# Wider fp32 products and fewer unread products in a recurrent attention stage

### What does this kernel compute?

```python
def step(h, x_t):                                   # 256 times, in order
    hid = jnp.broadcast_to(h[:, None, :], (Bn, Sn, Hn))
    combined = jnp.concatenate([hid, enc_hiddens], axis=2)
    score = jnp.tanh(jnp.einsum('bsk,kh->bsh', combined, W_att))
    score = jnp.einsum('bsh,h->bs', score, V_att[:, 0])
    attn = jax.nn.softmax(score, axis=-1)
    context = jnp.einsum('bs,bsh->bh', attn, enc_hiddens)
    inp = jnp.concatenate([x_t, context], axis=1)
    gz, gr, gh = jnp.split(inp @ Wi + b, 3, axis=1)
    rz, rr, rh = jnp.split(h @ Uh, 3, axis=1)
    z, r = jax.nn.sigmoid(gz + rz), jax.nn.sigmoid(gr + rr)
    hh = jnp.tanh(gh + r * rh)
    h_new = z * h + (1.0 - z) * hh
    return (h_new, h_new)
```

### Which lines change?

Six fp32 products of a step get a moving operand in which the 8 columns are repeated eight times (a broadcast on reading), so that they stream 64 columns and write 64 columns of their bank. Readers still take the first 8. Of the unread products, one of two with 448 columns and the one with 320 columns between the halves of the scores are taken out.

```diff
+                def eight_times(cols):
+                    return cols.unsqueeze(1).to_broadcast([P, B, B])
...
                     def input_part(gate, bank, s):
-                        pe.matmul(psum[:, bank, 0:B], cst["ident"][:], gx(gate, s), start=True, stop=False)
+                        pe.matmul(psum[:, bank, 0:B * B], cst["ident"][:], eight_times(gx(gate, s)), start=True, stop=False)
...
-                            pe.matmul(psum[:, 0, 0:B], wa_half[:], zh[:], start=True, stop=False)
+                            pe.matmul(psum[:, 0, 0:B * B], wa_half[:], eight_times(zh[:]), start=True, stop=False)
...
-                        pe.matmul(psum[:, 7, 0:B], uh[:, 2, :], hs, start=True, stop=True)\
+                        pe.matmul(psum[:, 7, 0:B * B], uh[:, 2, :], eight_times(hs), start=True, stop=True)\
                           .then_inc(sig["state_products_ready"], 1)
-                        pe.matmul(psum[:, 5, 0:B], uh[:, 1, :], hs, start=False, stop=False)
-                        pe.matmul(psum[:, 4, 0:B], uh[:, 0, :], hs, start=False, stop=False)
-                        keep_busy(3, 448, 2)
+                        pe.matmul(psum[:, 5, 0:B * B], uh[:, 1, :], eight_times(hs), start=False, stop=False)
+                        pe.matmul(psum[:, 4, 0:B * B], uh[:, 0, :], eight_times(hs), start=False, stop=False)
+                        keep_busy(3, 448)
                         for i in range(2):
                             pe.wait_ge(sig["tanh_ready"], 2 * s + i + 1)
                             for p in range(PAIRS):
                                 last = pe.matmul(psum[32 * p:32 * p + 32, 1, 0:C], vneg[:, i, :], th[:, i, p, :],
                                                  start=i == 0, stop=i == 1)
-                            if i == 0:
-                                keep_busy(3, 320)
                         last.then_inc(sig["scores_ready"], 1)
```

### Where does the old version spend its time?

How to read it: one execution, slowest core, us unless ns; L and a number is a source line. 1 busy time by engine, 2 the same in 40 slices (tenths; PEclk the granted TensorE clock), 3 DMA queues, 4 the chain that set the end, 5 groups by cost and what they waited for, 6 DMA issues and landing times. The chain is left out here.

```text
span 5723.7 us, 114464 instructions
## 1 busy us (share of the span) xinstructions
PE 4830.9 (84%) x46091; PEld 3112.9 (54%) x46383; DVE 2904.1 (51%) x9766; ACT 2083.3 (36%) x4120; POOL 574.5 (10%) x1302
## 2 busy tenths in 40 slices
PE   4489999999999997488988988889869897788784
PEld 3256666666666665355555555555534574565563
DVE  5634444444444444276776676767636423334343
ACT  2223222222222222166666666665634332222121
POOL 3300000000000001211111111111110000000000
PEclk6689988899989997699999999999979998888796
DMA  0010000000000001200000000000010001000000
GB/s 24 3 36 2 2 2 2 2 2 2 2 2 2 2 2 41 61 9 4 9 4 9 4 9 4 4 6 1 1 38 1 1 1 42 1 1 1 1 1 9
DMA packets 32296, 49.52 MB, mean 9 GB/s; under 512 B 8244, under 2 KB 23638, under 8 KB 31136
## 3 DMA queue, kind: packets, MB, share of 16 engines
q1 hardware_dynamic: 28448, 38.27, 2.1%
q10 hardware_dynamic: 2304, 2.11, 0.1%
q0 software_dynamic: 1024, 1.78, 0.1%
HBM read 37.72 MB, written 4.19 MB: 7 GB/s over the span
## 5 line engine op out<-in xcount | busy, mean ns | idle before, releaser
L1157 PE MATMUL psum<-g_still,ident_bf 128*128 128x512 bf16 (+6 forms) x3128 | 951.1, 352 | 76.5 <-issue 74.5
L2286 DVE TENSOR_REDUCE l_m<-psum 128x2 bf16<-128x512 f32 x768 | 504.1, 692 | 156.2 <-PE psum L1891 154.1
L1157 PEld LDWEIGHTS psum<-g_still,ident_bf 128*128 128x128 bf16 x3388 | 411.2, 139 | 145.9 <-issue 87.8
L2162 ACT ACTIVATE l_probs<-psum,l_mcol 128x1024 f32<-128x1024 f32 x384 | 406.3, 1109 | 163.3 <-PE psum L1929 163.3
L1891 PE MATMUL psum<-l_kb,l_qmb 32*128 32x256 bf16 x1536 | 297.0, 274 | 55.1 <-DVE l_m L2286 51.2
L1237 ACT ACTIVATE g_th<-g_pre 128x256 f32<-128x256 f32 x512 | 191.7, 417 | 353.2 <-DVE g_pre L1270 353.2
L1929 PE MATMUL psum<-l_qm,l_keys 32*128 32x256 f32 x3072 | 269.3, 424 | 13.3 <-issue 13.3
L1270 DVE TENSOR_TENSOR g_pre<-g_encp,psum 128x256 f32<-128x256 f32 x512 | 192.8, 418 | 172.3 <-PE psum L1188 123.5
L2173 ACT COPY l_heads_out<-psum 128x256 f32<-128x256 f32 (+1 forms) x292 | 130.0, 445 | 373.5 <-PE psum L1955 190.0
L1955 PE MATMUL psum<-l_probs,l_v 128*32 128x256 f32 x3072 | 224.3, 413 | 46.6 <-DVE l_o L2326 29.1
L2286 DVE TENSOR_REDUCE l_cm<-psum 128x4 bf16<-128x256 f32 x400 | 166.1, 428 | 180.0 <-PE psum L1891 179.8
(11 more groups left out here) (565 smaller groups left out, 10043.9 us busy)
## 6 DMA issues: line engine op xcount, KB each, us to landing
s_w<-in_S_w SPq DMA_DIRECT2D x16, 256.0 KB, 5.3
f_w<-in_F_w SPq DMA_DIRECT2D x2, 2048.0 KB, 10.6
l_wf<-in_L_W SPq DMA_DIRECT2D x6, 576.0 KB, 3.7
l_w<-in_L_W SPq DMA_DIRECT2D x1, 3072.0 KB, 10.8
l_nw<-in_L_nw SPq DMA_DIRECT2D x1, 2304.0 KB, 7.9
l_wc<-in_L_W SPq DMA_DIRECT2D x6, 384.0 KB, 3.0
h_w<-in_H_W ACTq DMA_DIRECT2D x16, 129.0 KB, 3.0
h_w<-in_H_W SPq DMA_DIRECT2D x16, 129.0 KB, 3.0
```

The costliest lines, as they stand in the source:

```text
L1157: pe.matmul(psum[:, bank, 0:cols], cst["ident_bf"][:], still[:, 0:cols], start=True, stop=True)
L2162: act.activation(probs[:, u % 2, chunk, :].rearrange("p (g n) -> p g n", g=GROUP), psum[:, 0:GROUP, S * chunk:S * chunk + S], ACT.Exp, bia ...
L2286: dve.tensor_reduce(place, psum[:, c.bank(("max", u, g)), 0:x.tiles * x.width] .rearrange("p (t k) -> p t k", t=x.tiles), AX.X, ALU.min)\
```

### How long did it take before?

| what | value |
|---|---|
| time, median of 3 runs | 5717.27 us (5701.21 to 5719.45) |
| the profiled execution: own time, span | 5725.5 us, 5723.7 us |
| TensorE products, weight loads, share of the span | 84%, 54% |
| VectorE, ScalarE, GpSimd | 51%, 36%, 10% |
| granted clock over the span, as a share of full speed | 0.882 |
| unread products (L1157), whole program | 951.1 us busy, 3128 of them |
| starts of the product of L1209 in three steps | 1000.46, 1006.78, 1014.45 us |

### What was predicted before the run?

The prediction took TensorE, between part and the score minimum, to bound each of 256 recurrent steps. From 5717 us it took 46 us for the full-clock step and 36 us for fewer falls: 5635 us, range 5560 to 5720.

### What happened to the run time?

Change in run time: -3.7%.

The kernel with the change takes 5502.4 us (median of 4 runs, 5487.26 to 5505.64) against 5713.9 us of the kernel before in the same comparison: a ratio of 0.963, 95% interval 0.960 to 0.965. That is 211 us less. The profiled execution went from a span of 5723.7 to 5485.5 us, and 222 of these 238 us lie in the recurrent stage.

What follows compares the result with a forecast made beforehand.

Steps and rivals of the forecast that it cites:

- scores that no longer wait for unread products: Recurrent step: second half of the scores starts near 1005.5 instead of 1005.77, 0.25 us less a step, 64 us in all.
- a fifth fewer falls, about 36 us: Recurrent stage: with small products streaming more columns, TensorE drops to its lower clock a fifth less often, about 36 us.
- 180 us of the stage as lost in falls: Recurrent stage: 7.03 us a step against 6.32 at full clock, so about 180 us are lost.
- The one fall that had been read: Recurrent stage, 1011.14 to 1013.46: clock at 0.52, right after the small products, making a step 7.67 us.
- The full-clock step: Recurrent step at full clock: 64 us gained by earlier scores, 18 us lost to wider products, net 46 us less.
- The cost of the widths on the path: Recurrent step: six wider products, much of them hidden behind weight loads, add 0.07 us to the path, 18 us in all.
- The delay that the forecast feared: Recurrent step: three widened products queued ahead of L1188, which starts 0.07 us after part is written, may delay it.
- the fillers taken away were what held the clock: Recurrent stage: every step then falls, some 120 more falls of 1.35 us, about 5833 us; slower given 0.16.

### Why was the prediction wrong?

The forecast was faster, 5635 us in a range of 5560 to 5720; the kernel took 5502 us, against 5714 before. The direction was right, and so were both gains that were named: scores that no longer wait for unread products (bf16 products that nothing reads), and fewer falls, stretches in which TensorE is granted the lower clock. Both terms were too small, one of them by far.

**The main cause: the wider products keep TensorE at its full clock through the recurrent steps.** With six products widened from 8 to 64 columns and every unread product kept, the clock of the stage went from 0.90 to 0.99 and the stage from 1792.0 to 1659.1 us. With the two unread products of a step out and the widths as before, the stage ran at a clock of 0.68 and took 2040.7 us. The whole change, at 0.99, takes 1569.6 us. So with the two unread products out the widths are worth 471 us in the profiled runs, and with them in 133. By the medians of the whole kernel it is 423 us (5925.5 to 5502.4) and 115 (5703.3 to 5588.5); the profiled run at the clock of 0.68 took 5967.1 us, the longest of six.

**The step that failed: "a fifth fewer falls, about 36 us".** The forecast took 180 us of the stage as lost in falls and let the change give back a fifth. The fifth had no row behind it. The one fall that had been read came right after the stretch of narrow products; that six of these would stream eight times as many columns was a reason to expect fewer falls, and nothing spoke for a fifth. In the event nearly all went: the clock gave back 143 us. The lost time, 180 us, was also read loosely: the three places between passes, about 18.4 us each, make up 36 us of it above three common steps, and the changed kernel still pays 34 us there. The falls inside the passes had cost 144 us, and 3 are left.

**The full-clock step: forecast 46 us, measured 79.** The reading that the scores waited for the unread products and not for the second Tanh was right. Its size was off on both sides. The gain was put at 0.25 us a step, with 0.1 us from the end of the second Tanh to the second half of the scores; the weights of that half now start 0.05 us after it, and with the widths in, the two unread products had cost 0.35 us (6.36 against 6.01). The cost of the widths on the path was put at 0.07 us. The delay that the forecast feared is there: the query's last product starts 0.10 us after its operand `part` is written (1005.11 to 1005.21) instead of 0.07. A step cost 0.04 us more with the unread products kept; without them no cost is seen: 6.01 us is the full-clock step of the changed kernel, and with narrow products and the same two unread products out, the three steps that ran wholly at the full clock took 6.01 us too.

**The other side: "the fillers taken away were what held the clock", with 5833 us.** The forecast named this as the strongest way to a slower kernel, and its sum had no term for it. It was a true account of one half of the change: with the unread products taken away alone the kernel took 5925.5 us. The price was too low because it counted one fall of 1.35 us in every step: 79 of the 252 distances between steps became 9.6 us, whole steps at 1.2 GHz. The width in the other half of the change forestalls this: with both, the clock is 0.99.

The section "What's actually happening" of the page "TensorE: Matmul & The Clock Gate" of the Trainium skill says that a clock gate passes half or all pulses according to how busy the array has been. The trace agrees with the two levels: with the unread products out and narrow widths, all four stretches of a step of 9.6 us show 0.50, and a stretch of the next step shows 1.00. The section "HAM oscillation — how this bites in real kernels" puts such falls down to gaps in which the engine idles. Here they come without gaps in the rows of products, and the measurement decides: with the unread products out and narrow widths, these rows are busy for 2008.4 of 2040.7 us, 98%, at a clock of 0.68, and in the whole change for 1512.1 of 1569.6 us, 96%, at 0.99. The ends of these rows are modelled, so the 98% is what the profile counts as busy, and not a measure of how much the array streams.

What stays open is how much of the width is needed, and at which place in the step. With the two input products and the one with `wa_half` alone wide, 19 falls were left and the kernel took 5529.9 us. A kernel in which only the three products with `uh` are wide was not tried, nor was any width between 8 and 64 columns. What it is in a wider product that holds the clock is not shown; the runs show only that the width does.

### What carries over to other kernels?

Busy time in the profile doesn't tell whether TensorE will keep its clock: read the granted clock of the stage and the distances between equal instructions of successive steps, and count the falls. In this stage rows that were 98% busy went with a clock of 0.68. Where small products sit on a chain and the clock falls behind them, try widening their moving operand by a broadcast: here it held the clock at 0.99 for at most 0.04 us a step, where unread products with narrow widths held it at 0.90 and stood in front of work that waits. Don't take such unread products away on a reading of the full-clock path alone: here that by itself shortened the full-clock step from 6.32 to 6.01 us and made the kernel 222 us slower.

### What did the runs show of the hardware that was not expected?

- Products that stream 64 columns instead of 8 in fp32 took hardly more of the queue's time: the three products with `uh` took 0.72 us instead of 0.69 to the start of the next product, and their weight loads start about 0.22 us apart at either width. The section "The mechanism" of the page "TensorE: Matmul & The Clock Gate" of the Trainium skill says that a weight load is pulled ahead of products in flight when it goes to rows of the array that don't conflict or to the background weight buffer. The trace agrees that loads overlap products: in the changed kernel the loads of the second of these products (L1197) start at 1005.73, while the first (L1195) runs from 1005.51 for 0.43 us, by its modelled end. Which of the two cases it is, no run here shows.
- Two changes that each act on the clock don't add up. The widths alone took 133 us from the stage, the two unread products taken out alone added 249 us (1792.0 to 2040.7), and both together took 222 us.
- Without width and without the two unread products, the low clock did not only come for a part of a step: whole steps of 9.6 us stayed at 1.2 GHz although TensorE's rows show no idle time in them.
